# Context rows packed into five full matrix products, with a small on-chip copy and half of the table clears moved

### What is the reference?

```python
# x: (32, 64, 256), ctx: (32, 1601, 256), padded; 200 windows of 16 rows at a stride of 8
summary = einsum('bnf,mf->bnm', windows, ws_w)          # windows: (32, 200, 4096)
qk, qv = summary @ qa_wk.T, summary @ qa_wv.T
q_scores = softmax(einsum('qh,bnh->bqn', qa_q, qk) * scale, axis=-1)
memory = einsum('bqn,bnh->bqh', q_scores, qv)
h = h + rmsnorm(memory, mn_w)                            # h = layernorm(x)
x = x + rmsnorm(h, hn_w)
x = x + latent_attention(layernorm(x))                   # the middle stage
x = x + experts_top4(layernorm(x))                       # rows scattered into a table by expert
```

### What was edited?

A batch has 201 context blocks. The first 128 fill a plane and take three products over 128 rows. Of the other 73 the three products need 219 rows, and these are put into two products of 128: the second plane holds the 73 rows, and the last 55 of them once more, loaded a second time. One of the two products takes the low parts of the 73 rows and, in 18 rows more, the high parts of the first 18, which GpSimd copies by a transfer of 36 KB from n_hi into n_lo. The other takes the high parts of all 128 rows, against low probabilities in the first 73 rows and high ones in the others. So there are five products where there were six. The probabilities of the second plane are laid out by four copies ahead of the transposes and mixed by three small operations behind their split, all on VectorE. The context is laid out in memory so that a load has 4 KB in a row for each partition, and a buffer of raw context is freed by the products, where it was freed by the split into low parts. Of the 40 clears of the table, 24 stay in the context stage, and 16 move to the middle stage; all are issued by SyncE, where GpSimd issued them.

```diff
-NROW = 112
-NREST = 96
-NBLK = NROW + NREST
+FULL = 128
+NBLK = NWIN + 1
+AGAIN_AT = 96
+REST = NBLK - FULL
+AGAIN = 2 * REST - P
...
+        pt_hi = sb("pt_hi", [P, 4, P], F32R)
+        pt_lo = sb("pt_lo", [P, 4, P], F32R)
+        pt_both, pt_mix = pt_hi[:, 2:4], pt_lo[:, 2:4]
+        pick = sb("pick", [P, 2])
+        prob_x = sb("prob_x", [P, 2, P])
...
             def load_n(t, c):
-                for rows, kt in ((NROW, 0), (NREST, 1)):
-                    sp.dma_start(n_raw[c % 2][0:rows, kt],
-                                 io["ctxN"][bass.ds(2 * t, 2), kt * NROW:kt * NROW + rows, c * CF:(c + 1) * CF]
-                                 .rearrange("b p f -> p b f")).then_inc(n_landed[c % 2], 16)
+                for plane, (rows, name) in enumerate(((FULL, "ctxN"), (P, "ctxR"))):
+                    sp.dma_start(n_raw[c % 2][0:rows, plane], io[name][bass.ds(t, 1), c].rearrange("o p b f -> p (o b) f"))\
+                      .then_inc(n_landed[c % 2], 16)
+
+            def free_n(t, c):
+                sp.wait_ge(pw_done, 2 * CH * t + 2 * (c - 1))
...
-            with sp.Fori(1, PAIRS - 1) as t:
+            def pair(t, row=None):
                 for c in range(CH):
                     sp.wait_ge(t_lo_done, CH * t + (CH + c - 1))
                     load_t(t + 1, c)
-                    sp.wait_ge(n_lo_done, 2 * CH * t + 2 * (c - 1))
+                    free_n(t, c)
                     load_n(t, c)
+                    if row is not None and c < 2:
+                        routing.clear(sp, routing.lent(attention_weights.bias_row), row + c * routing.CLEARED)
+
+            sp.wait_ge(routing.filled, 1)
+            with sp.Fori(1, 1 + E) as t:
+                pair(t, t * ROWS - ROWS)
+            rest = range(1 + E, 1 + routing.EARLY // 2)
+            for t in rest:
+                pair(t, E * ROWS + (t - rest[0]) * 2 * routing.CLEARED)
+            with sp.Fori(rest[-1] + 1, PAIRS - 1) as t:
+                pair(t)
...
+            lent = routing.lend(pool, attention_weights.bias_row)
+
+            def again(t):
+                for c in range(CH):
+                    for b in range(2):
+                        pool.wait_ge(n_hi_done, 2 * CH * t + (2 * c + b + 1))
+                        pool.dma_start(n_lo[b][AGAIN_AT:AGAIN_AT + AGAIN, 1, :], n_hi[b][0:AGAIN, 1, :])\
+                            .then_inc(repeated[b], 16)
+
+            for t in range(PAIRS):
+                again(t)
+            routing.give_back(pool, lent)
...
             def split_n(t, c, b):
                 dve.wait_ge(n_hi_done, 2 * CH * t + (2 * c + b + 1))
-                dve.tensor_tensor(n_lo[b][:, :, :], n_raw[c % 2][:, :, b, :], n_hi[b][:, :, :].bitcast(F32),
+                dve.tensor_tensor(n_lo[b][:, 0, :], n_raw[c % 2][:, 0, b, :], n_hi[b][:, 0, :].bitcast(F32),
                                   ALU.subtract).then_inc(n_lo_done, 1)
+                dve.tensor_tensor(n_lo[b][0:REST, 1, :], n_raw[c % 2][0:REST, 1, b, :],
+                                  n_hi[b][0:REST, 1, :].bitcast(F32), ALU.subtract).then_inc(rest_lo_done, 1)
...
+            def copy_rest(t):
+                dve.wait_ge(exp_done, t + 1)
+                if not (isinstance(t, int) and t == 0):
+                    dve.wait_ge(pt_ready, t)
+                for h in range(2):
+                    at = 1 - h + FULL
+                    dve.tensor_copy(prob_x[:, h, 0:REST], prob[:, at:at + REST]).then_inc(pt_mixed, 1)
+                    dve.tensor_copy(prob_x[:, h, REST:P], prob[:, at + AGAIN:at + REST]).then_inc(pt_mixed, 1)
...
+                dve.wait_ge(pt_lo_done, t + 1)
+                dve.tensor_scalar(pt_mix[:, :, :], pt_mix[:, :, :].bitcast(F32), pick[:, 0:1], None, ALU.mult)\
+                   .then_inc(pt_mixed, 1)
+                dve.wait_ge(pt_mixed, 7 * t + 5)
+                dve.scalar_tensor_tensor(pt_mix[:, :, :], pt_both[:, :, :].bitcast(F32), pick[:, 1:2],
+                                         pt_mix[:, :, :].bitcast(F32), ALU.mult, ALU.add).then_inc(pt_mixed, 1)
+                dve.wait_ge(pt_mixed, 7 * t + 6)
+                dve.tensor_copy(pt_both[AGAIN_AT:AGAIN_AT + AGAIN, :, :], pt_both[0:AGAIN, :, :]).then_inc(pt_mixed, 1)
...
+                            copy_rest(t + 1)
                             split_n(t + 1, 0, 0)
                             copy_pt(t + 1)
...
-                i = 0
-                for kt in range(2):
-                    for x, y in hi_lo_products(pt_hi, pt_lo, n_hi[b], n_lo[b]):
-                        mm = pe.matmul(ps_w[b][:, :], x[:, kt, b, :, :], y[:, kt, :], start=i == 0, stop=i == 5)
-                        i += 1
+                for i, (x, y) in enumerate(hi_lo_products(pt_hi, pt_lo, n_hi[b], n_lo[b])):
+                    pe.matmul(ps_w[b][:, :], x[:, b, :], y[:, 0, :], start=i == 0, stop=False)
+                pe.wait_ge(rest_lo_done, 2 * CH * t + (2 * c + b + 1))
+                pe.wait_ge(repeated[b], 16 * CH * t + 16 * (c + 1))
+                if b == 0 and c == 0:
+                    pe.wait_ge(pt_mixed, 7 * t + 7)
+                pe.matmul(ps_w[b][:, :], pt_both[:, b, :], n_lo[b][:, 1, :], start=False, stop=False)
+                mm = pe.matmul(ps_w[b][:, :], pt_mix[:, b, :], n_hi[b][:, 1, :], start=False, stop=True)
...
                 pe.wait_ge(exp_done, t + 1)
+                pe.wait_ge(pt_mixed, 7 * t + 4)
                 if not (isinstance(t, int) and t == 0):
                     pe.wait_ge(pt_lo_done, t)
-                for kt in range(2):
-                    for h in range(2):
-
-                        mm = pe.transpose(ps_p[0:NROW, :].rearrange("p (k b h q) -> p k b h q", k=2, b=2, h=2)
-                                          [:, kt, :, h, :],
-                                          prob[:, 1 - h + kt * NROW:1 - h + (kt + 1) * NROW], ident[:, :])
+                planes = ps_p[:, :].rearrange("p (k h q) -> p k h q", k=4, h=2)
+                for h in range(2):
+                    pe.transpose(planes[:, 0:2, h, :], prob[:, 1 - h:1 - h + FULL], ident[:, :])
+                    mm = pe.transpose(planes[:, 2:4, h, :], prob_x[:, h, :], ident[:, :])
...
+            sp.wait_ge(routing.filled, 3)
+            for e in range(E):
+                for row in range(e * ROWS + ROWS // 2, (e + 1) * ROWS, routing.CLEARED):
+                    routing.clear(sp, blank[S:P, :], row)
...
-            pool.wait_ge(routing.cleared, 16 * routing.CLEARS)
...
+                if n == 5 + ROWS // 2 // P:
+                    pool.wait_ge(routing.cleared, 16 * routing.CLEARS)
...
+    def clear(self, sp, ones, row):
+        src = ones.rearrange("p (o f) -> p o f", o=1).to_broadcast([64, 2, 4 * self.WIDE])
+        dst = self.xs[bass.ds(row, self.CLEARED), :]
+        sp.dma_start(dst.rearrange("(c p r) d -> p c (r d)", p=64, r=4), src).then_inc(self.cleared, 16)
...
+    n = ctx.reshape(PAIRS, 2, NT, CH, CF).transpose(0, 3, 2, 1, 4)
+    rest = [n[:, :, FULL:NBLK], n[:, :, FULL + AGAIN:NBLK]]
```

More of the change, by code:

```diff
@@ L186, in cross_attention @@
         t_lo = [halves[:, 2 + i] for i in range(2)]
-        n_raw = [sb(f"n_raw{i}", [NROW, 2, 2, CF]) for i in range(2)]
-        n_hi = [sb(f"n_hi{i}", [NROW, 2, CF], F32R) for i in range(2)]
-        n_lo = [sb(f"n_lo{i}", [NROW, 2, CF], F32R) for i in range(2)]
+        n_raw = [sb(f"n_raw{i}", [P, 2, 2, CF]) for i in range(2)]
+        n_hi = [sb(f"n_hi{i}", [P, 2, CF], F32R) for i in range(2)]
+        n_lo = [sb(f"n_lo{i}", [P, 2, CF], F32R) for i in range(2)]
         attention_weights.place_staged_bias(n_raw[0][:, :, :, :].rearrange("p k b f -> p (k b f)"))
@@ L196, in cross_attention @@
         w_lo = [sb(f"w_lo{i}", [P, 2, CT, 2, S], F32R) for i in range(2)]
-        pt_hi = sb("pt_hi", [NROW, 2, 2, 2, S], F32R)
-        pt_lo = sb("pt_lo", [NROW, 2, 2, 2, S], F32R)
+        pt_hi = sb("pt_hi", [P, 4, P], F32R)
[3 more added lines that the diff above has]
+        prob_x = sb("prob_x", [P, 2, P])
         pw = [sb(f"pw{i}", [P, CF]) for i in range(2)]
-        prob = sb("prob", [P, 1 + 2 * NROW])
+        prob = sb("prob", [P, 2 + NWIN])
         other = sb("other", [P, NWIN])
@@ L205, in cross_attention @@
         den = sb("den", [P, 1])
-        a1 = sb("a1", [P, DK, S])
+        a1, qa_q = [x[:, 0:DK * S].rearrange("p (k q) -> p k q", k=DK) for x in (score, other)]
         rden = sb("rden", [P, PAIRS])
         ws = rows[:, :, :].rearrange("p (s m x) d -> p s m (x d)", s=2, m=DK)
-        qa_q = sb("qa_q_sb", [P, DK, S])
         qa_wk, qa_wv = [x[:, :].rearrange("p (k d) -> p k d", k=DK) for x in pw]
@@ L250, in cross_attention @@
         pt_hi_done = sem("pt_hi_done")
+        pt_mixed = sem("pt_mixed")
+        rest_lo_done = sem("rest_lo_done")
+        repeated = [sem(f"repeated{b}") for b in range(2)]
         pt_lo_done = sem("pt_lo_done")
@@ L291, in _ @@
                 if c >= 2:
-                    sp.wait_ge(n_lo_done, 2 * (c - 1))
+                    free_n(0, c)
                 load_n(0, c)
```

(61 more changed lines are left out.)

### What does the profiler show before the change?

How to read it: one execution, slowest core, us unless ns; L and a number is a source line. 1 busy time by engine, 2 the same in 40 slices (tenths; PEclk the granted TensorE clock), 3 DMA queues, 4 the chain that set the end, 5 groups by cost and what they waited for, 6 DMA issues and landing times. The chain is left out here.

```text
span 1258.7 us, 24405 instructions
## 1 busy us (share of the span) xinstructions
PE 1181.2 (94%) x7917; PEld 1065.2 (85%) x7917; DVE 922.1 (73%) x1652; ACT 832.1 (66%) x1465; POOL 376.9 (30%) x413
## 2 busy tenths in 40 slices
PE   7999999999999999999878999975999999999995
PEld 6989999999999999999767777863889889889885
DVE  1477787777777877777656777764888888888883
ACT  1367787877787788877645454532677777777764
POOL 2000000000000000000011454465186676676675
PEclk9999999999999999999999999976999999999998
DMA  4497999899989985655310111113565576566563
GB/s 171 150 301 227 243 250 245 246 250 244 246 246 247 245 230 175 199 183 175 96 51 1 36 50 42 42 64 109 177 161 162 137 173 158 146 169 168 147 146 36
DMA packets 103989, 205.77 MB, mean 163 GB/s; under 512 B 18665, under 2 KB 45553, under 8 KB 103922
## 3 DMA queue, kind: packets, MB, share of 16 engines
q1 hardware_dynamic: 81010, 166.78, 43.3%
q0 software_dynamic: 22912, 38.17, 15.9%
HBM read 164.93 MB, written 42.12 MB: 164 GB/s over the span
## 5 line engine op out<-in xcount | busy, mean ns | idle before, releaser
L493 DVE TENSOR_TENSOR n_lo<-n_raw,n_hi 112x1024 fp32r<-112x1024 f32 x128 | 156.3, 1221 | 14.9 <-ACT n_hi L368 14.7
L631 PE MATMUL ps_m<-v_hi,w_hi 128*128 128x256 f32 x512 | 150.1, 293 | 4.5 <-DVE w_lo L498 4.5
L498 DVE TENSOR_TENSOR w_lo<-ps_v,w_hi 128x512 fp32r<-128x512 f32 x128 | 87.7, 685 | 89.1 <-ACT w_hi L380 89.1
L1472 POOL DMA_DIRECT2D r_xs<-a_bias_row x40 | 24.5, 612 | 413.0 <-PE ps_s L598 413.0
L631 PE MATMUL ps_m<-v_hi,w_lo 128*128 128x256 f32 x512 | 144.8, 283 | 0.0
L631 PE MATMUL ps_m<-v_lo,w_hi 128*128 128x256 f32 x512 | 144.7, 283 | 0.0
L598 PE MATMUL ps_s<-halves,g_hi 128*128 128x404 f32 x512 | 141.5, 357 | 0.2 <-DVE halves L488 0.2
L1815 POOL DMA_INDIRECT out<-e_y,e_token x64 | 112.7, 1761 | 84.0 <-ACT e_y L1869 66.0
L368 ACT ACTIVATE n_hi<-n_raw 112x1024 fp32r<-112x1024 f32 x128 | 135.1, 1055 | 1.1 <-DMA n_raw<-ctxN 1.1
L488 DVE TENSOR_TENSOR halves<-stage,halves 128x1616 fp32r<-128x1616 f32 x64 | 117.8, 1841 | 14.9 <-ACT halves L361 14.9
L1890 ACT ACTIVATE stage<-e_ps_u,e_gub 128x512 f32<-128x512 f32 (+1 forms) x96 | 59.3, 618 | 102.9 <-PE e_ps_u L2031 58.2
(11 more groups left out here) (282 smaller groups left out, 3360.4 us busy)
## 6 DMA issues: line engine op xcount, KB each, us to landing
stage<-ctxT SPq DMA_DIRECT2D x64, 808.0 KB, 6.7
n_raw<-ctxN SPq DMA_DIRECT2D x64, 448.0 KB, 5.8
n_raw<-ctxN SPq DMA_DIRECT2D x64, 384.0 KB, 7.0
e_gu_raw<-gu SPq DMA_DIRECT2D x48, 512.0 KB, 5.1
r_xs<-a_bias_row POOLq DMA_DIRECT2D x40, 514.0 KB, 4.6
e_dn_raw<-dn SPq DMA_DIRECT2D x24, 512.0 KB, 4.5
e_x_raw<-r_xs SPq DMA_DIRECT2D x16, 514.0 KB, 4.8
rows<-ws_w SPq DMA_DIRECT2D x4, 1024.0 KB, 7.3
```

The lines of the kernel that those rows point to most:

```text
L493: dve.tensor_tensor(n_lo[b][:, :, :], n_raw[c % 2][:, :, b, :], n_hi[b][:, :, :].bitcast(F32), ALU.subtract).then_inc(n_lo_done, 1)
L498: dve.tensor_tensor(w_lo[c % 2][:, :, :, b, :].rearrange("p h k q -> p k h q"), ps_v[b][:, :].rearrange("p (k h q) -> p k h q", k=CT, h=2) ...
L631: mm = pe.matmul(ps_m[:, 0:D], x[:, h, k, :, :], y[:, ft, :], start=c == 0 and h == 0 and k == 0 and i == 0, stop=c == CH - 1 and h == 1 a ...
```

### What were the times without the change?

| | us |
|---|---|
| median of three runs | 1263.65 (1261.68 to 1263.81) |
| profiled execution, its own time | 1260.47 |
| its span in the trace | 1258.7 |
| PE busy in the span | 1181.2 (94%) |
| DVE busy | 922.1 (73%) |
| ACT busy | 832.1 (66%) |
| POOL busy | 376.9 (30%) |

### What did the forecast say?

The prediction took TensorE, busy all the time, to bound the context stage; 30 - 18 - 3 - 1 = 8 us faster gave 1255.6 us, range 1242 to 1276 us, with chances 0.58 faster, 0.14 within 0.2%, 0.28 slower.

### Faster or slower?

The edit cost 9.3% of the run time.

| | before | after |
|---|---|---|
| median, us | 1262.66 (1261.15 to 1263.81) | 1378.86 (1375.55 to 1384.63) |
| ratio | | 1.0925 [1.0904, 1.0946] |
| span of the profiled execution, us | 1258.7 | 1377.6 |
| PE busy, us | 1181.2 | 1205.7 |
| last matmul of the context stage starts at, us | 644.70 | 760.82 |

What follows compares the result with a forecast made beforehand.

Steps and rivals of the forecast that it cites:

- 30 us less for 128 matmuls: Context stage, TensorE: six products become five in each of 128 blocks, at 0.235 us each, 30 us off.
- 18 us back at the ends of the pairs: End of each pair: transposes wait for four small copies behind VectorE's split of w, 1.1 us x 16 = 18 us back.
- 3 us for the small transfer: Copy from n_hi into n_lo before the fourth product: 0.05 us a step on average, 64 steps, 3 us lost.
- 1 us for the later and larger loads: Context loads of 1024 KB, released later by the products, make ScalarE late by 1 to 2 us; 1 us in all.
- the strongest way to the other side: Small transfer behind context loads lands 4.0 us after n_hi, holding TensorE 34 us, ending at 1288 us; slower overall: chance 0.28.
- the room between a block's high parts and its fourth product: Second batch: n_hi ends at 320.16, fourth product falls at 323.43, leaving 3.3 us for wait, issue and landing.
- the moved clears: Clears moved to the middle stage meet idle DMA engines there and cost nothing.

### Why was the prediction wrong?

The forecast was 1255.6 us, 8 us faster: 30 us less for 128 matmuls, 18 us back at the ends of the pairs, 3 us for the small transfer and 1 us for the later and larger loads. It named a late transfer as the strongest way to the other side: 0.7 us in 48 steps, 34 us, ending at 1288 us (its own sum with 34 us in the place of the 3 gives 1287), which its range of 1242 to 1276 us left out. Measured were 1378.86 us.

**The main cause is the 36 KB transfer from n_hi into n_lo: it waits in the DMA engines behind context loads issued just ahead of it.** TensorE stood still 104 us ahead of the products that need the copied rows (the fourth of a block's five), and about 31 us more went into matmuls at the lower clock. With GpSimd copying the rows by an operation of its own, and all else as in the changed kernel, the waits were 3.5 us, the clock from 100 to 600 us 1.00 and the time 1262.82 us; with the copy of the rows left out altogether the time was 1254.47 us. The sum of the context stage is -30 (products) + 104 (waits) + 31 (clock) = 105 us of the 116 us that it grew. Of the other 11 us, 6 are at the ends of the pairs, where the transposes of the probabilities start later and take longer, and 2 lie ahead of the first block; the rest was not traced.

**The step that failed is the size of the transfer's term, 3 us where it measured 104.** The forecast took 2.5 to 3.3 us for the landing of 36 KB, from a median of 4.6 us for clears of 514 KB; the wait behind the loads was named, but as a rival and at a third of its size. A median says little about a transfer that is needed at one point of a cycle. On engines with nothing else to do the 18 rows landed in 1.8 us; issued at a pair's first block behind a burst of 2,346 KB they took 7.0 to 8.3 us, near to what the burst needs by estimate: at the 324 to 366 GB/s of the full stretch, about 7 us. Behind the 1,024 KB of the last pair they took 2.7 us. In this kernel the bytes issued ahead of the small transfer set its time, and not its own bytes. The Trainium skill, page "DMA: Bandwidth & Descriptors", section "Anatomy of one DMA — SWDGE (gpsimd) path", puts a GpSimd transfer's fixed part at about 2.0 us; the 1.8 us of the quiet stretches, from issue to landing, are a little less, and they decide here. The same page of the Trainium skill, "DMA: Bandwidth & Descriptors", says in its section "Queues, rings and completion order" that a DMA engine turns between the queues by packets of several descriptors. No run here shows single turns; the trace has, between the issue of one such copy and its first packet, 322 packets of the other queue, 3.7 KB each on average and some 20 for each of 16 engines.

**The search was in the wrong place.** The forecast worked out the room between a block's high parts and its fourth product for the second batch of each quarter, 3.3 us, and gave the first batch no term. But over half of the waits, 56 us, came at the first block of a pair. The kernel before shows that the room was no larger there: the high parts of that block were ready at 317.71 us, and its fourth product would fall at 320.14 + 0.70 us, 3.1 us later.

```profile
316.65 1.06 ACT L368 ACTIVATE n_hi<-n_raw 112x1024 fp32r<-112x1024 f32 x1
...
320.14 0.40 PE L611 MATMUL ps_w<-n_hi,pt_hi 112*128 112x512 f32 x1
```

In the changed kernel the copy for this block was issued 0.3 us behind the last of the loads (a median), and its first packet started 4.4 us after its issue, against 1.1 us in quiet stretches.

**The later release was counted at ScalarE alone.** The forecast asked whether the loads still land in time for ScalarE, and they did: it idled 0.0 us ahead of the high parts. What else the loads would meet was not asked. With the raw buffers freed by the split into low parts, as before the change, and the transfer kept, the kernel took 1275.78 us with 25 us of waits. Neither half does the damage alone: the late release with GpSimd's own copy left 3.5 us of waits, the transfer with the early release a quarter of the 104 us. The two together cost more than their sum, and the forecast added them up. The size of the loads, 1,024 KB instead of 832 KB, was not varied by itself.

**The clears add to the bursts.** The forecast gave the moved clears nothing. On the kernel before, moving them did cost nothing that could be measured (ratio 1.0005 [0.9990, 1.0021]). Beside the transfer they did: with none of them in the context stage the waits were 59 us and the stage was 58 us shorter, though that kernel took 1376.77 us, since the middle stage then waited for all 40.

**The clock was not in the sum.** Behind a wait of 3.4 us a matmul of 512 columns took 0.79 us instead of 0.40, and 89 us of the stage were at half clock, where it had been 3 us before. The waits inside these stretches left out, that cost about 31 us.

**What held.** The products went as counted: four and five start 0.23 us apart at full clock, and with the copy of the rows left out the products of the blocks took 29 us less than before. The pairs' ends give much of it back, as forecast: in the same kernel the transposes started later, for the four small copies of the probabilities, by 0.8 us per pair (12 us in all), and they and the step to the scores took 3 us longer: 15 us where 18 were forecast. Of the 30 us, 8 to 10 were left in the time; nearly 3 us went ahead of the first block, and the rest was not traced. With GpSimd copying the rows nothing was left (1262.82 us, a ratio of 0.9998 to before). VectorE's second split took 0.94 us beside that copy instead of 0.68; that this is what cost the 8 us is likely, but not shown. With the four small copies put ahead of VectorE's split that they waited behind, that kernel took 1257.52 us; most of the wait then moved from the transposes to the low parts of the probabilities (8.1 us).

### What carries over to other kernels?

A small transfer on the path of the busiest engine is to be priced by what is in the DMA engines when it is issued: list the loads issued in the last few microseconds and divide their bytes by the rate. Whoever changes when a buffer comes free changes when its load starts, and so what that load runs into; ask it of every transfer with little room, at each position of the cycle, and not of a median. If an engine can move the rows, compare its cost, on itself and on its neighbours, with the longest landing and not with the shortest.

### What did the runs show of the hardware?

- The same 36 KB transfer landed after 1.8 us on idle DMA engines, after 2.7 us behind 1,024 KB of loads on another queue and after 7.0 to 8.3 us behind 2,346 KB. While these loads filled the engines, no packet of one such copy moved for 3.6 us after its issue, against 1.1 us in quiet stretches.
- GpSimd's copy of 18x512 took from 0.61 to 2.24 us between 200 and 560 us, 1.14 in the middle, and VectorE's subtraction of 73x512 beside it mostly 1.09 us instead of 0.68. How the two meet was not tested.
- Around the first wait of most pairs (up to 4.7 us), TensorE's clock fell to its lower level, 1.2 GHz, and the matmuls behind the wait ran at it; this cost about 31 us beside the 104 us of the waits themselves.
